# Attention with three PSUM banks for score products and one bank for weighed values

**Profiler page.** The page is one execution under the profiler, slowest core; times in us unless marked ns, Lnnn a source line. Parts: engine busy times, 40 slices in busy tenths (PEclk is TensorE's granted clock), DMA queues, the critical chain, the costliest instruction groups (busy, mean ns, idle before and its releaser), DMA issues. The chain is left out here.

```text
span 2661.5 us, 50596 instructions
## 1 busy us (share of the span) xinstructions
PE 2178.9 (82%) x15620; PEld 1604.4 (60%) x15620; DVE 1945.3 (73%) x5227; ACT 1433.5 (54%) x2918; POOL 1253.0 (47%) x1074
## 2 busy tenths in 40 slices
PE   6658888888888886768997999388988789899990
PEld 5524444454444444757776888267777677678770
DVE  6677677677667766779885777378887888767775
ACT  4204555455445555757765666255553767556660
POOL 3232322231232223627874566567775287736561
PEclk8858899889789898888998999699999889999995
DMA  2021121112112113411125776200100111357656
GB/s 69 18 85 60 61 67 68 49 64 78 54 61 68 66 49 112 159 60 34 42 82 178 236 243 237 73 25 24 32 16 0 40 37 46 127 185 239 232 203 189
DMA packets 146721, 250.55 MB, mean 94 GB/s; under 512 B 20305, under 2 KB 100227, under 8 KB 136030
## 3 DMA queue, kind: packets, MB, share of 16 engines
q1 hardware_dynamic: 128350, 213.90, 24.4%
q0 software_dynamic: 18176, 34.14, 3.8%
HBM read 165.20 MB, written 85.63 MB: 94 GB/s over the span
## 5 line engine op out<-in xcount | busy, mean ns | idle before, releaser
L1016 DVE TENSOR_REDUCE attn_rowmax<-psum 128x1 f32<-128x512 f32 (+3 forms) x748 | 452.7, 636 | 232.2 <-PE psum L823 227.5
L766 ACT ACTIVATE attn_probs<-psum 128x512 f32<-128x512 f32 (+1 forms) x704 | 378.0, 562 | 433.3 <-PE psum L823 424.7
L814 PE MATMUL psum<-attn_qs,attn_ks 51*128 51x512 bf16 (+3 forms) x1024 | 270.5, 327 | 64.4 <-ACT attn_probs L766 59.2
L814 PE MATMUL psum<-attn_ks,attn_qs 48*128 48x512 bf16 (+3 forms) x1088 | 292.3, 335 | 20.8 <-DVE attn_rowmax L1016 15.3
L1356 POOL DMA_INDIRECT experts_answers<-ffn1a_y_rows,ffn1a_out_row x156 | 163.5, 1048 | 115.2 <-ACT ffn1a_y_rows L1426 75.3
L1356 POOL DMA_INDIRECT experts_answers<-ffn1b_y_rows,ffn1b_out_row x156 | 155.6, 998 | 121.6 <-ACT ffn1b_y_rows L1426 83.8
L683 POOL TENSOR_TENSOR attn_rstd<-attn_var_eps,minus_half 128x4 f32<-128x4 f32 x18 | 18.3, 1018 | 405.3 <-DVE attn_var_eps L993 405.3
L823 PE MATMUL psum<-attn_mask_qk 64*128 64x64 bf16 (+2 forms) x1496 | 200.7, 217 | 0.0
L823 PE MATMUL psum<-attn_mask_kq 64*128 64x64 bf16 (+2 forms) x1408 | 187.0, 215 | 0.0
L1724 DVE TENSOR_TENSOR ffn1b_hl<-ffn1b_h,ffn1b_hh 128x1024 fp32r<-128x1024 f32 x142 | 174.0, 1225 | 11.3 <-issue 0.9
L1724 DVE TENSOR_TENSOR ffn1a_hl<-ffn1a_h,ffn1a_hh 128x1024 fp32r<-128x1024 f32 x142 | 174.0, 1225 | 10.9 <-issue 0.4
(11 more groups left out here) (423 smaller groups left out, 6407.0 us busy)
## 6 DMA issues: line engine op xcount, KB each, us to landing
ffn1a_w_ring<-experts_packed SPq DMA_DIRECT2D x39, 1026.5 KB, 5.1
ffn1b_w_ring<-experts_packed SPq DMA_DIRECT2D x39, 1026.5 KB, 5.1
attn_qs<-attn_spread SPq DMA_DIRECT2D x72, 192.0 KB
attn_ks<-attn_spread SPq DMA_DIRECT2D x72, 192.0 KB
ffn1a_x_in<-experts_slots SPq DMA_DIRECT2D x39, 264.0 KB, 4.8
ffn1b_x_in<-experts_slots SPq DMA_DIRECT2D x39, 264.0 KB
gla_answers<-experts_answers SPq DMA_DIRECT2D x32, 256.0 KB, 3.1
ffn1b_h<-experts_answers SPq DMA_DIRECT2D x16, 512.0 KB, 5.6
```

The costliest lines, as they stand in the source:

```text
L766: act.activation(probs[:, j % RING, 0:n], ps_exp[j % 2][:, 0:n], ACT.Exp, scale=SCALE).then_inc(exp_ready, 1)
L814: last = pe.matmul(out[:, a * n:(a + 1) * n], stationary[k][r * ROWS:r * ROWS + rows, at, tile_of(w)], moving[k][r * ROWS:r * ROWS + rows, ...
L1016: dve.tensor_reduce(rowmax[:, NT - 1 - w, h:h + len(heads)], score_bank(n, j)[:, 0:len(heads) * width_of(w)].rearrange("p (a c) -> p a c", ...
```

**Old kernel.**

- Time, median of 3 runs: 2660.17 us (2658.05 to 2663.05)
- The profiled execution: 2663.31 us, its span 2661.5 us
- Attention's score products, first to last: 162.1 to 1020.9 us
- Granted TensorE clock, mean: 0.893 of full speed
- Busy over the span: PE 82%, DVE 73%, ACT 54%, POOL 47%
- Row maxima on DVE: x748, 452.7 us busy, 232.2 us idle before them
- Exponentials on ACT: x704, 378.0 us busy, 433.3 us idle before them

**Computes.**

```python
qkv = jnp.einsum('bsi,oi->bso', x, W_qkv)
Q, K, V = jnp.split(qkv, 3, axis=-1)          # 16 heads of 8 channels each
Q, K = (apply_rope(Q), apply_rope(K))
scores = jnp.einsum('bhqd,bhkd->bhqk', Q, K) / jnp.sqrt(jnp.float32(d_k))
scores = jnp.where(causal, scores, -jnp.inf)
attn = jax.nn.softmax(scores, axis=-1)
out = jnp.einsum('bhqk,bhkd->bhqd', attn, V)
out = out.transpose(0, 2, 1, 3).reshape(B, S, d_model)
return jnp.einsum('bsi,oi->bso', out, W_o)
```

**Change tried.** Bank 4, which held the weighed values of every other group, becomes the third bank for score products, and all four groups of weighed values use bank 5. Score unit j now waits for the maxima of unit j - 3 where it waited for unit j - 2, save for the first two units of a sequence, which wait as before. The first sequence's score units go round five banks, before four. The weighing of group g now waits for the read of group g - 1, before for that of group g - 2.

```diff
-        ps_score = [m.psum[:, 2, :], m.psum[:, 3, :]]
-        ps_o = [m.psum[:, 4, :], m.psum[:, 5, :]]
+        ps_score = [m.psum[:, 2, :], m.psum[:, 3, :], m.psum[:, 4, :]]
+        ps_o = m.psum[:, 5, :]
         is_first = lambda n: isinstance(n, int) and n == 0
-        score_bank = lambda n, j: (ps_score + ps_exp)[j % 4] if is_first(n) else ps_score[j % 2]
+        score_bank = lambda n, j: (ps_score + ps_exp)[j % 5] if is_first(n) else ps_score[j % 3]
...
-                        act.activation(oT[:, :], ps_o[g % 2], ACT.Copy).then_inc(o_read, 1)
+                        act.activation(oT[:, :], ps_o, ACT.Copy).then_inc(o_read, 1)
...
                 if not is_first(n):
-                    pe.wait_ge(max_read, n * UNITS + (j + 1))
-                elif j >= 4:
-                    pe.wait_ge(max_read, j - 1)
+                    pe.wait_ge(max_read, n * UNITS + max(j, min(j + 1, 2)))
+                elif j >= 5:
+                    pe.wait_ge(max_read, j - 2)
...
-                    pe.wait_ge(o_read, s * 4 + (g + 1))
+                    pe.wait_ge(o_read, s * 4 + (g + 2))
...
-                            last = pe.matmul(ps_o[g % 2][32 * hh:32 * hh + 32, kt * P:N], v_aug[k][:, kt, 4 * g + hh, :],
+                            last = pe.matmul(ps_o[32 * hh:32 * hh + 32, kt * P:N], v_aug[k][:, kt, 4 * g + hh, :],
```

More of the change, by code:

```diff
@@ L742, in end_of @@
                 act.wait_ge(oT_psum, s * 4 + 1)
-                act.activation(oT[:, :], ps_o[1], ACT.Copy).then_inc(o_read, 1)
+                act.activation(oT[:, :], ps_o, ACT.Copy).then_inc(o_read, 1)
             def tokens_of(s):
@@ L1061, in _ @@
                 dve.memset(mparts[f][:, :, 3 * HALF:P], 0.0)
-            dve.memset(ps_o[1], 1.0).then_inc(pv_done, 1)
+            dve.memset(ps_o, 1.0).then_inc(pv_done, 1)
             dve.memset(oT[:, 0:1], 0.0).then_inc(pv_done, 1)
```

**Effect.** New time over old: 0.9936, so faster.

The changed kernel takes 2646.04 us (2637.92 to 2648.72, 5 runs) against 2660.17 us before (2658.05 to 2663.05, 5 runs): a ratio of 0.9936, with a 95% interval of 0.9922 to 0.9951. It is 14.1 us faster. In a second measurement (2641.26 against 2660.62 us) the ratio was 0.9933 (0.9913 to 0.9952). The ratios leave out an execution that is over 1.5% slower than the fastest of its kernel.

The account below looks back on a forecast made before the run. No engine is full inside attention; TensorE sets the order, waiting by turns for exponentials and maxima. Keeping 0.3 to 0.4 us of each sequence's 2.6 us saves about 6 us over 16 sequences: 2654 us, range 2643 to 2661 us.

Parts of the forecast that it names:

- TensorE waits for maxima, and that a third bank bridges most of it: Loop over sequences: weight loads waited 42.0 us for row maxima; one more unit of lead bridges nearly all.
- the early waits: Early in a sequence: VectorE has no gaps and TensorE soon stops 0.92 us for normalised values, so arriving earlier gains nothing.
- the wait for the exponentials: Exponent ring, 90.2 us of waits: TensorE reaches them earlier and stays longer; 0.3 to 0.4 of 2.6 us per sequence kept.
- The pace of 0.96 us a unit: Middle of a sequence: despite a 0.81 us score wait, four units passed from 695.29 to 699.14 us, 0.96 us each.
- one bank for the weighed values costs nothing: Weighing: each group is copied out two units after weighing, the next weighed eight or more later; no cost.
- The risk named: Denser matmuls lower TensorE's granted clock, giving 2668 us; slower by over 0.2% had chance 0.07.

**Why the prediction was right in direction and short in size.**

**The main cause.** The kernel is 14.1 us faster (ratio 0.9936) because TensorE may run three score units ahead of VectorE's maxima where it could run two. With the new banks kept and only the old waits put back the kernel took 2666.98 us, ratio 1.0005. Where the granted clock is the same in both traces but for the last 1 us, a sequence takes 50.16 us and took 51.21: 1.05 us less, 17 us over 16 sequences. A higher clock is not the cause: in the second measurement, 19.4 us faster, the mean granted clock was 0.898 to 0.901, and 0.895 to 0.905 beside it in the kernel before.

**That TensorE waits for maxima, and that a third bank bridges most of it: right.** These waits of its weight loads fell from 42.0 to 16.2 us. The forecast had it bridge nearly all of them; in part of the sequences a wait of 0.82 us stays, one unit later than before.

**That the early waits are not worth anything: right.** The stretch from the transposes after unit 3 to the transposing of the normalised values took 3.3 us in every sequence but the first and the last, before and after, and the matmuls' wait for the normalised values grew from 14.5 to 23.5 us. Three units of lead in the first half alone: ratio 1.0001.

**That the wait for the exponentials, which free the two banks of the exponent units, swallows most of the rest, so that only 0.3 to 0.4 us of a sequence is kept: wrong, and this is the term that was mis-sized.** It measured 1.05 us at the same clock, three times as much (14.1 us in all, where 6 were forecast). The waits of the weight loads for an exponential did grow, from 90.2 to 110.7 us, but the idle time of the matmuls for it did not: 59.2 us before, 52.9 and 59.0 us in two traces after. Two things failed in the reading. The pace of 0.96 us a unit was taken over four units from 695.29 to 699.14 us of the kernel before, and the weight loads between them show what it is made of:

```profile
696.90 0.09 PEld L814 LDWEIGHTS psum<-attn_qs,attn_ks 51*128 51x128 bf16 x1
...
697.53 0.09 PEld L814 LDWEIGHTS psum<-attn_qs,attn_ks 51*128 51x128 bf16 x1
...
698.27 0.10 PEld L814 LDWEIGHTS psum<-attn_qs,attn_ks 51*128 51x128 bf16 x1
```

The four units took 1.61, 0.63, 0.74 and 0.87 us. The first holds the wait of 0.81 us for a maximum itself, and transposes; during the last the clock had fallen to 1.2 GHz, as the window shows (columns: length in us, busy us of the five engines, granted clock 0.82, DMA share, GB/s):

```profile
695.00:700.00 5.00, 4.21 (x51) 2.32 (x45) 4.69 (x11) 2.56 (x6) 0.49 (x1) 0.82 0.02 3
```

So 0.96 us was not the pace that the exponentials set. The stretch is not typical either: in only two of the 16 sequences before, those of 53.3 and 54.3 us, does a wait as long as this come there. And the account was carried over to units that were not read. In units 31 to 36, where VectorE puts a normalisation between two maxima, the two waits for maxima, 0.43 and 0.24 us, were nearly all time lost: the stretch went from 4.61 to 4.01 us. Three units of lead in units 30 to 37 alone saved 0.68 us a sequence at the same clock; in units 22 to 29 alone it saved nothing, for VectorE was still behind and a wait of 0.36 us came up at unit 30 in its place; in units 22 to 37 it saved 1.07 us and 0.55% in all.

**That one bank for the weighed values costs nothing: right.** The run with the old waits shows no cost (ratio 1.0005), and at the weighing TensorE waited in no trace for the copy that frees the bank.

**The risk named, a lower clock from denser matmuls: it did not come.** The mean granted clock was 0.893 in the profiled execution before and 0.897 to 0.903 after.

**What no step of the prediction had: the length of a sequence moves with the clock as much as with the waits.** Before, nearly every sequence settles at 51.2 us, with 1.2 GHz in its first 6 us and again near 20 us. Kernels with only part of the lead, in units 0 to 21 or 30 to 37, saved 0.2 and 0.68 us a sequence at the same clock, yet stayed at a mean of 51.2 us (ratios 1.0001 and 0.9983). In their traces the low stretches lie elsewhere; that this took the saving back is the likely reading and not tested. With 1.05 us saved the mean came free of it, at 50.1 and 50.3 us in two traces. That the low stretches alone move a sequence this much is shown by the old kernel with six matmuls in its idle time: with two score banks as before, and the clock at 2.4 GHz in the first 8 us, one sequence took 49.39 us, while others, with half the clock in part of the time from 24 to 40 us, took 51.5 to 51.8. The Trainium skill, page "TensorE: Matmul & The Clock Gate", Part 1, says that the window over which TensorE's activity is watched is free-running and does not start anew with the kernel; the traces agree so far, as one and the same loop body meets its low stretch in different places (sequences of 49.94 to 51.02 us in one trace of the changed kernel). Why the length of 51.2 us holds against savings of 0.2 and 0.7 us and gives way at 1.05 stays open; no run isolates it. A larger saving is no warrant either: in one execution of 2660.1 us of the changed kernel with six matmuls more in its idle time, nearly every sequence took 51.2 us again.

**What to carry to other kernels.**

Before a wait is called hidden, read the stretch in a typical repetition of the loop, with its granted clock beside it, and read every stretch in which that wait occurs. Look for stalls inside the stretch from which a pace is taken. A longer ring pays where the reader falls behind for a short while and nothing later waits for the same reader; a ring widened over only part of such a backlog hands the wait on to where the widening ends. Where a loop's repetitions all have one length and the clock falls at one place in each, judge a partial change by repetitions at the same clock: here parts worth +0.15% and -0.17% made -0.55% together.

**What the runs showed of the hardware.**

- TensorE's clock fell to 1.2 GHz with no idle time over 1 us before it: from 714.5 to 722.5 us of the kernel before TensorE was busy for 6.09 of 8 us at a granted clock of 0.98, and the low stretch began at 722.1 us, in the stop for the normalised values, which lasted 0.92 us in all. With six matmuls in such stops the clock stayed at 2.4 GHz through the 8 us behind them, in every sequence but the first.
- Raising the clock in one place moved the fall elsewhere: the kernel before with these six matmuls had a mean clock of 0.901 to 0.909, against 0.895 to 0.905 beside it, and gained nothing that can be measured (0.9993).
- In the changed kernel the same six matmuls gave 2602.8 and 2608.9 us in two executions at a clock of 0.926 and 0.923, some 35 us below the whole change alone, 2640.1 us in a third at 0.908, and 2660.1 us in a fourth at 0.898. What holds the clock up in some executions and not in others is open.
